# Tabulating V instead of U by pair of adapters, and spreading the token ids with one matmul

**Trace summary.** One profiled execution on the slowest core, in us unless ns is written; L12 is line 12 of the kernel. 1 busy time (PEld: TensorE's weight loads), 2 busy tenths in 40 slices (PEclk: granted clock), 3 DMA queues, 4 the chain that ended last, 5 costly groups with the idle time before them and its releaser, 6 DMA issues.

```text
span 173.9 us, 6429 instructions
## 1 busy us (share of the span) xinstructions
PE 166.7 (96%) x2360; PEld 128.1 (74%) x2360; DVE 89.8 (52%) x213; ACT 48.6 (28%) x97; POOL 82.3 (47%) x194
## 2 busy tenths in 40 slices
PE   5899799999999999999999999999999999999992
PEld 5878357677878687777868786888688777868761
DVE  4285856879935455365618362645455371508010
ACT  2235136207302331150306022302322160304021
POOL 4502777775737363635556363837463044306200
PEclk9999999999999999999999999999999999999999
DMA  4699942204444195338415830763194249006406
GB/s 139 229 348 330 267 170 90 55 26 138 124 126 128 39 292 190 123 122 299 169 44 170 313 122 23 224 258 128 54 307 154 106 123 340 19 0 239 127 4 241
DMA packets 16161, 27.82 MB, mean 160 GB/s; under 512 B 3858, under 2 KB 3986, under 8 KB 16146
## 3 DMA queue, kind: packets, MB, share of 16 engines
q1 hardware_dynamic: 13842, 22.39, 39.9%
q0 software_dynamic: 2304, 5.25, 8.6%
HBM read 18.85 MB, written 8.78 MB: 159 GB/s over the span
## 4 chain that ended last, share of the span: by engine, by line
PE 84%; SPq 5%; DMA 5%; issue 1%; DVE 1%; DVEq 1%; ACT 1%
PE o_ps L739 60%; PE y_ps L739 12%; PE z_ps L739 8%; DMA wt_sb<-in_L_cond_Wt_dram 5%; PE p_ps L739 2%; SPq L227 2%; SPq L230 1%; SPq L237 1%; SPq L235 1%; DVEq L668 1%; DVE u_tab L541 0%; DVE cross_all L541 0%; SPq L240 0%; ACT cross L388 0%; SPq L242 0%
## 5 line engine op out<-in xcount | busy, mean ns | idle before, releaser
L739 PE MATMUL o_ps<-g,yy 128*128 128x512 f32 x384 | 92.1, 395 | 0.0
L739 PEld LDWEIGHTS o_ps<-g,yy 128*128 128x128 f32 x384 | 70.8, 188 | 16.1 <-issue 0.8
L337 POOL COPY u_sel<-u_tab 128x64 f32 x128 | 27.6, 239 | 49.6 <-PE z_ps L739 47.5
L316 POOL DMA_INDIRECT w_all<-in_L_cond_weights_dram,w_rows x32 | 31.7, 990 | 13.0 <-issue 10.6
L635 DVE COPY y_all<-y_ps 128x512 f32<-128x512 f32 x32 | 20.6, 686 | 15.9 <-PE y_ps L739 15.9
L676 DVE COPY o_sb<-o_ps 128x512 f32<-128x512 f32 x15 | 9.7, 686 | 34.6 <-PE o_ps L739 34.6
L422 ACT ACTIVATE yy<-y_all 128x512 fp32r<-128x512 f32 x32 | 19.7, 633 | 18.5 <-DVE y_all L635 18.2
L642 DVE TENSOR_TENSOR yy<-y_all,yy 128x512 fp32r<-128x512 f32 x32 | 20.9, 691 | 3.1 <-ACT yy L422 2.7
L325 POOL DMA_INDIRECT v_sel<-v_table,v_rows x16 | 18.0, 1125 | 6.3 <-issue 6.3
L441 ACT ACTIVATE o_sb<-o_ps 128x512 f32<-128x512 f32 x16 | 8.7, 595 | 37.9 <-PE o_ps L739 37.9
L668 DVE COPY w_sel<-w2T 64x64 f32 x64 | 12.6, 196 | 13.0 <-issue 7.9
(11 more groups left out here) (115 smaller groups left out, 105.1 us busy)
## 6 DMA issues: line engine op xcount, KB each, us to landing
x_raw<-in_x_dram SPq DMA_DIRECT2D x16, 512.0 KB, 4.2
out_dram<-o_sb SPq DMA_DIRECT2D x14, 512.0 KB, 4.0
w_sb<-in_L_cond_W_dram SPq DMA_DIRECT2D x4, 256.0 KB, 3.6
wb_sb<-in_L_cond_W_base_dram SPq DMA_DIRECT2D x4, 256.0 KB, 5.9
wp_sb<-in_L_cond_Wp_dram SPq DMA_DIRECT2D x2, 512.0 KB, 7.8
wt_sb<-in_L_cond_Wt_dram SPq DMA_DIRECT2D x1, 1024.0 KB, 8.9
out_dram<-o_sb SPq DMA_DIRECT2D x4, 256.0 KB, 2.2
w_all<-in_L_cond_weights_dram,w_rows POOLq DMA_INDIRECT x32, 2.5
```

The source lines that it names most:

```text
L316: pool.indirect_dma_start(out=w3_all[:, j, :], out_offset=None, in_=w3_flat, in_offset=bass.IndirectOffsetOnAxis(ap=w3_rows[:, j:j + 1], a ...
L337: nc.gpsimd.tensor_copy(u_sel[u][:, :, b, RANK * part:RANK * part + RANK], u_tab[:, :, bass.ds(e, 1), :].rearrange("p k a r -> p k (a r)") ...
L739: return nc.tensor.matmul(dst, lhsT, rhs, start=start, stop=stop)
```

**Starting point.**

| | before |
|---|---|
| time, median of 3 runs | 176.65 us (176.42 to 176.67) |
| time of the profiled execution | 176.03 us |
| its span, first to last instruction | 173.9 us |
| TensorE matmul (PE) busy | 166.7 us, 96% |
| VectorE (DVE) / ScalarE (ACT) / GpSimd (POOL) busy | 89.8 / 48.6 / 82.3 us |
| chain that ended last, share of PE | 84% |
| share of DMA in that chain | 5%, all of it wt_sb |
| granted TensorE clock | 1.00 throughout |

**Task.**

```python
x = x + L0(x)      # each line: x is (64, 64, 512), 64 batch entries
x = x + L1(x)
x = x + einsum('bct,bcd->bdt', x, W2[tok2])   # one of 8 64x64 matrices for each entry
x = x + einsum('bct,bcd->bdt', x, W3[tok3])   # one of 200
# L0: e = tok0[b] of 4
h = einsum('bsi,ji->bsj', x, Wt)
z = einsum('bsj,brj->bsr', h, A[e])           # rank 16
l = einsum('bsr,bor->bso', z, B_w[e])
L0 = einsum('bsi,oi->bso', x, W_base) + einsum('bso,po->bsp', l, Wp) * scaling[e]
# L1: f = tok1[b] of 7 that occur, in tables of 8
L1 = einsum('btd,od->bto', x, W) + einsum('btr,bor->bto', einsum('btd,brd->btr', x, A1[f]), Bm[f]) * scalings[f]
```

**Modification.** The term of the pair moves from U to V. U's table shrinks to 4 + 8 blocks; V's table grows to 512 + 128 rows and is made on chip by four matmuls of 32 rows by 128 columns (the tile `cross` against `v1`), added to `v0g1` by VectorE. `v0T` now holds the high and low parts side by side, so a product with both parts takes two matmuls for each chunk instead of three. U0 and V0 are transposed together from one tile, `vu`. The ids are loaded on ScalarE's DMA queue as four single rows, and a matmul with ones writes them to all partitions. In the load order the blocks 2 and 3 of w_base go behind w_t. The first 12 gathers of W3 instead of 17 are made in the setup, six of them ahead of `plus_wb(2)`; then 4 in each turn instead of 3. The second quad has tiles of its own for W2 and W3.

```diff
-W3_FIRST = 17
-W3_TURN = 3
+W3_FIRST = 12
+W3_TURN = 4
...
-        v_table = nc.dram_tensor("v_table", [R0 + R1, D], F32, kind="Internal").ap()
+        v_table = nc.dram_tensor("v_table", [EF * RANK + R1, D], F32, kind="Internal").ap()
...
+        ids_row = sb("ids_row", [1, 4, BATCH], I32)
+        ids_f = sb("ids_f", [1, 4, BATCH])
+        ones_row = sb("ones_row", [1, PART])
...
+        vu = sb("vu", [PART, D])
+        v0T = sb("v0T", [PART, KC, 2, R0], F32R)
...
-        cross_all = sb("cross_all", [PART, E1, E0, RANK])
-        cross = sb("cross", [PART, 2, EF * RANK], F32R)
-        v0g1 = sb("v0g1", [R0, D])
-        u_tab = sb("u_tab", [PART, KC, E0 + EF, RANK])
+        cross = sb("cross", [PART, 2, R0])
+        v0g1 = sb("v0g1", [PART, D])
+        v_tab = sb("v_tab", [PART, E1 // 2, D])
+        u_tab = sb("u_tab", [PART, KC, E0 + E1, RANK])
...
-            sp.dma_start(ids[:, 3, :], e3_ids.partition_broadcast(PART)).then_inc(e3_in, 16)
             for h in range(2):
                 sp.dma_start(wp_sb[:, 2 * h:2 * h + 2, :], wp_rows[:, 2 * h:2 * h + 2, :]).then_inc(wp_in[h], 16)
             sp.dma_start(s0_sb[:, :], s0.partition_broadcast(PART)).then_inc(b0_in, 16)
             sp.dma_start(b0_sb[:, :, :, :], b0.rearrange("e (p s) r -> p e s r", s=KC)).then_inc(b0_in, 16)
-            for k in range(2, KC):
-                load_wb(k)
             sp.dma_start(a1_sb[:, :], a1.rearrange("f r d -> (f r) d")).then_inc(a1_in, 16)
             sp.dma_start(a0_sb[:, :], a0.rearrange("e r d -> (e r) d")).then_inc(a0_in, 16)
             sp.dma_start(w2_sb[:, :, :], w2.rearrange("e (a j) d -> (e a) j d", j=W2J)).then_inc(w2_in, 16)
             sp.dma_start(wt_sb[:, :, :], w_t.rearrange("(c p) d -> p c d", p=PART)).then_inc(wt_in, 16)
+            for k in range(2, KC):
+                load_wb(k)
             sp.dma_start(s1_sb[:, :], s1.partition_broadcast(PART)).then_inc(b1_in, 16)
             sp.dma_start(b1_sb[:, :, :, :], b1.rearrange("e (p s) r -> p e s r", s=KC)).then_inc(b1_in, 16)
-            for n, t in enumerate((e0_ids, e1_ids, e2_ids)):
-                rows = PART if n < 2 else 1
-                sp.dma_start(ids[0:rows, n, :], t.partition_broadcast(rows)).then_inc(ids_in, 16)
...
-            sp.dma_start(v_table[R0:, :], v1[:, :]).then_inc(table_out, 16)
-            sp.wait_ge(setup_act, ACT_DONE["v0g1"])
-            sp.dma_start(v_table[0:R0, :], v0g1[:, :]).then_inc(table_out, 16)
+            sp.dma_start(v_table[EF * RANK:, :], v1[:, :]).then_inc(table_out, 16)
+            sp.wait_ge(setup_dve, DVE_DONE["v_3"])
+            sp.dma_start(v_table[0:EF * RANK, :].rearrange("(g p) d -> p g d", p=PART), v_tab[:, :, :]).then_inc(table_out, 16)
...
-                        for part, e in ((0, (code >> at) & (E0 - 1)), (1, ((code >> at) & (EF - 1)) + E0)):
+                        for part, e in ((0, (code >> at) & (E0 - 1)), (1, ((code >> (at + 2)) & (E1 - 1)) + E0)):
...
+            pool.wait_ge(rows_set, 1)
+            gather_w3(range(0, W3_FIRST // 2))
             for k in range(2, KC):
                 plus_wb(k)
-            pool.wait_ge(rows_set, 1)
-            gather_w3(range(0, W3_FIRST - 2))
+            gather_w3(range(W3_FIRST // 2, W3_FIRST - 1))
             pool.wait_ge(code_set, 1)
-            pool.wait_ge(setup_act, ACT_DONE["u0"])
-            pool.wait_ge(setup_dve, DVE_DONE["up_3"])
+            pool.wait_ge(setup_act, ACT_DONE["gu1"])
             place_u(0, 0)
-            gather_w3(range(W3_FIRST - 2, W3_FIRST))
-            pool.wait_ge(table_out, 32)
-            pool.wait_ge(v_rows_set, 4)
+            gather_w3(range(W3_FIRST - 1, W3_FIRST))
...
+            for n, t in enumerate((e0_ids, e1_ids, e2_ids, e3_ids)):
+                act.dma_start(ids_row[:, n, :], t.partition_broadcast(1)).then_inc(ids_in, 16)
...
+                link(nc.vector.scalar_tensor_tensor(out=ef_ids[:, 0, :], in0=ids[:, 1, :], scalar=float(E0 - 1),
+                                                    in1=ids[:, 0, :], op0=ALU.mult, op1=ALU.add))
...
+            dve.wait_ge(ids_in, 64)
+            nc.vector.memset(ones_row[:, :], 1.0).then_inc(ids_f_set, 1)
+            nc.vector.tensor_copy(ids_f[:, :, :], ids_row[:, :, :]).then_inc(ids_f_set, 1)
             find_row_shift()
+            dve.wait_ge(ids_spread, 1)
+            nc.vector.tensor_copy(ids[:, :, :].rearrange("p n b -> p (n b)"), o_ps[3][:, PART:PART + 4 * BATCH]).then_inc(ids_set, 1)
+            find_w3_rows()
...
-            add_w3(0)
             dve.wait_ge(setup_dve, DVE_DONE["w2T"])
             dve.wait_ge(code_set, 1)
             place_w2(0)
-            dve.wait_ge(setup_act, ACT_DONE["gu1"])
-            for k in range(KC):
-                read(f"up_{k}", u_tab[:, k, E0:, :].rearrange("p (f e) r -> p f e r", f=E1),
-                     bank_of(f"up_{k}").rearrange("p (f e r) -> p f e r", f=E1, e=E0),
-                     gu1[:, k, :, :].unsqueeze(2).to_broadcast([PART, E1, E0, RANK]), ALU.add)
+            dve.wait_ge(setup_act, ACT_DONE["v0T"])
+            vuT = bank_of("vuT").rearrange("p (k m r) -> p k m r", k=KC, m=2)
+            read("vuT", v0T[:, :, 1, :], vuT[:, :, 0, :], v0T[:, :, 0, :].bitcast(F32), ALU.subtract)
+            scale(E1, b1_in, b1_sb, b1_by, s1_sb)
+            dve.wait_ge(ident2_set, 2)
+            add_w3(0)
+            copy("cross", cross_sum[:, :], bank_of("cross")[:, R0:2 * R0])
+            dve.wait_ge(setup_dve, DVE_DONE["cross_lows"])
+            read("cross", cross_sum[:, :], bank_of("cross")[:, 0:R0], cross_sum[:, :], ALU.add)
+            dve.wait_ge(setup_dve, DVE_DONE["cross"])
+            nc.vector.tensor_tensor(cross[:, 0, :], cross_sum[:, :], is_e[:, :].to_broadcast([PART, R0]),
+                                    ALU.mult).then_inc(setup_dve, 1)
+            dve.wait_ge(setup_dve, DVE_DONE["cross_even"])
+            nc.vector.tensor_tensor(cross[:, 1, :], cross_sum[:, :], cross[:, 0, :],
+                                    ALU.subtract).then_inc(setup_dve, 1)
+            place_w2(1, w2_next)
+            dve.wait_ge(setup_act, ACT_DONE["v0g1"])
+            read("v0g1", v0g1[0:R0, :], bank_of("v0g1")[0:R0, :], v0g1_low[:, :], ALU.add)
+            add_w3(1, w3_next)
+            find_v_rows()
+            dve.wait_ge(setup_act, ACT_DONE["v0g1_both"])
+            for g in (2, 1, 0, 3):
+                read(f"v_{g}", v_tab[:, g, :], bank_of(f"v_{g}"), v0g1[:, :], ALU.add)
...
+                if c == 1:
+                    pe.wait_ge(ids_f_set, 2)
+                    mm(o_ps[3][:, PART:PART + 4 * BATCH], ones_row[:, :], ids_f[:, :, :].rearrange("p n b -> p (n b)"),
+                       True, True).then_inc(ids_spread, 1)
+            pe.wait_ge(ids_set, 1)
...
-            free_bank("u0T")
+            free_bank("vu")
             pe.wait_ge(b_scaled, 1)
             pe.wait_ge(setup_dve, DVE_DONE["a0T"])
             pe.wait_ge(setup_act, ACT_DONE["wpT_2"])
             pe.wait_ge(wt_in, 16)
             for s in range(KC):
-                mm(bank_of("u0T")[0:R0, :], b0_now[:, s, :, :].rearrange("p e r -> p (e r)"), wpT[:, s, :],
+                mm(bank_of("vu")[0:R0, :], b0_now[:, s, :, :].rearrange("p e r -> p (e r)"), wpT[:, s, :],
                    s == 0, s == KC - 1)
-                last = mm(bank_of("u0T")[R0:, :], a0T[:, s, :], wt_sb[:, s, :], s == 0, s == KC - 1)
+                last = mm(bank_of("vu")[R0:, :], a0T[:, s, :], wt_sb[:, s, :], s == 0, s == KC - 1)
             last.then_inc(setup_ps, 1)
+            free_bank("gu1T")
+            pe.wait_ge(setup_dve, max(DVE_DONE["a1T"], DVE_DONE["wb_low_1"]))
+            gu1T_part(range(0, 2))
+            free_bank("vuT")
+            pe.wait_ge(setup_act, ACT_DONE["vu"])
+            flip("vuT", vu, KC)
+            pe.wait_ge(setup_dve, DVE_DONE["wb_low_3"])
+            gu1T_part(range(2, KC)).then_inc(setup_ps, 1)
...
-            free_bank("gu1T")
-            pe.wait_ge(setup_dve, DVE_DONE["a1T"])
-            gu1T_part(range(0, 2))
-            free_bank("v0T")
-            pe.wait_ge(setup_act, ACT_DONE["v0"])
-            flip("v0T", v0, KC, R0)
-            gu1T_part(range(2, KC)).then_inc(setup_ps, 1)
             free_bank("cross")
-            pe.wait_ge(setup_dve, DVE_DONE["v0T"])
-            product(bank_of("cross")[:, 0:R1], lambda a, k: v0T[:, a, k, :, :].rearrange("p t r -> p (t r)"),
-                    lambda b, k: a1T[:, b, k, :]).then_inc(setup_ps, 1)
+            pe.wait_ge(setup_dve, DVE_DONE["vuT"])
+            for k in range(KC):
+                both = (0, v0T[:, k, :, :].rearrange("p h r -> p (h r)"), 2 * R0)
+                high = (1, v0T[:, k, 0, :], R0)
+                for a, rhs, n in ((high, both) if k == KC - 1 else (both, high)):
+                    last = mm(bank_of("cross")[:, 0:n], a1T[:, a, k, :], rhs, k == 0 and a == 0, k == KC - 1 and a == 0)
+            last.then_inc(setup_ps, 1)
+            free_bank("gu1")
```

(161 more changed lines are left out.)

21 lines of the change are left out of this document (7 added, 14 removed), and 4 rows, old and new, of the table ORDER.

**After the run.** Faster: a run takes 1.6% less time than it did.

| | before | after |
|---|---|---|
| time, median (4 runs each) | 176.53 us (175.89 to 176.67) | 173.41 us (173.09 to 173.91) |
| ratio after / before | | 0.9839, 95% interval 0.9801 to 0.9878 |
| span of the profiled execution | 173.9 us | 171.6 us |
| TensorE busy | 166.7 us | 165.2 us |
| TensorE waits for the product with w_t | 0.5 us | none |

By the interval the kernel got faster by 1.2 to 2.0%, that is 2.2 to 3.5 us. The two spans differ by 2.3 us. The turns themselves did not change: from the first `reduce` to the end of the span it is 173.9 - 42.17 = 131.7 us before and 171.6 - 39.77 = 131.8 us after. All of the gain was made in the setup.

The account below looks back on a forecast made before the run. TensorE was taken to bound the kernel, almost without a gap once w_t has landed. Net matmul work 2.7 + earlier start 1.2 - VectorE 0.4 = 3.5 us gave 173.1 us, between 171.8 and 175.4 us.

Parts of the forecast that it names:

- the larger term: Setup on TensorE: matmul work removed less work added, net 2.7 us, against 1.2 us for the earlier start.
- The turns stay the same: Turns, from 42.17 us on: they keep the same matmuls, so the time moves with the start of the first reduce.
- Matmuls removed and added, net 2.7 us: TensorE in the setup: 2.2 + 0.3 + 1.0 + 0.5 us removed, 0.9 + 0.4 us added.
- The product with w_t starts 1.2 us earlier: Setup: w_t lands some 1.5 us earlier; TensorE's waits of 0.7 us (wpT copy) and 0.5 us (w_t) are taken.
- VectorE takes back 0.4 us: VectorE places W2, splits V0 and scales B ahead of the v1 transposes; TensorE waits there, costing 0.4 us.
- The ways to lose: Setup: late w_base blocks hold TensorE 5 us, ending at 178.1 us; or float32 matmuls run serially, 175.6 us.
- The other fear: V's table on TensorE: the four float32 matmuls run one after another, losing about 2.5 us, time 175.6 us.
- the term for the early start: Start of TensorE's product with w_t: 1.2 us gained from waits of 0.7 and 0.5 us.

**Why the prediction was right.**

The kernel went from 176.53 to 173.41 us, inside the forecast of 171.8 to 175.4 us and 0.3 us from its 173.1 us. The main cause is the one that was forecast as the larger term: TensorE, which has almost no slack in the setup once w_t has landed, has less to multiply there. From the start of the product with w_t to the first `reduce` of the turns it needed 22.39 us before and 19.99 us after, and the rest of the kernel took the same 131.7 to 131.8 us in both. Two runs show that this is the cause. With eight matmuls of the size of the old product with the pair table put back, and nothing else changed, the stretch was 22.03 us. That kernel took 175.61 us, but this median mixes two levels: 174.34 us in the six executions with a mean granted clock of 0.998 or more, and 176.24 us in the four with 0.989 or 0.990, so the cause rests on the stretch and not on that time. With the id path (the ids spread by a matmul) and the order of loads undone, so that only the tables and what goes with them were left of the change, the stretch was 19.98 us, once the 1.70 us of lower clock in it are taken off, and the two executions at full clock took 173.64 and 173.68 us.

Point by point:

- **The turns stay the same.** Right, within 0.1 us.
- **Matmuls removed and added, net 2.7 us.** Nearly right. Within the stretch the work fell by 2.85 us. The parts were 0.44 us for the cross product (0.5 forecast), 0.91 us for V0 times g1 (1.0), and 2.57 us less 1.07 us for the pair term (2.5 less 0.9). The four 32-row float32 matmuls did work at once: they are eight records of 0.59 to 0.70 us each, and the next matmul starts 1.07 us after the first of them; the product with w_t, whose records ran in pairs, started one pair every 0.43 us. The Trainium skill, in "TensorE: Matmul & The Clock Gate", Part 3 on packing small matmuls, has four 32-row tiles at once as 3.07 times as fast. By the traces eight such records at 0.43 us each would be an estimated 3.4 us, 3.2 times the 1.07 us; by this estimate the trace agrees. What the sum put too low was the id matmul: it and the wider transpose were booked at 0.4 us, while the matmul alone took 1.07 us in the profiled execution, and 0.69 us in two others. It also stands ahead of the stretch and not in it. The wider transpose cost nothing (0.35 us to the next start, 0.39 us before).
- **The product with w_t starts 1.2 us earlier.** This step failed. Its premise held: the transfer landed at 18.3 us instead of 19.7 (though not by the order of loads alone). But the product started at 19.78 us in both traces, because TensorE was not free sooner. The new id path stands ahead of all of g01: the matmul, a copy out of PSUM and the rows of W3 came before VectorE's first cast of w_base, and g01 started at 10.25 us instead of 8.52. The prediction priced the id matmul as a piece of work, and never followed what waits behind it. With the ids loaded by broadcasts again g01 started at 8.52 us and the product at 18.39 us, so 1.39 us earlier. With the loads of w_base back ahead of w_t and the id matmul kept, w_t landed at 18.7 us, TensorE started at 19.08 us without waiting for it, and the kernel took 173.44 us, the same within its spread: TensorE's backlog hid the transfer. Only with the ids by broadcasts as well did w_t land as late as before, at 19.9 us. So the 1.5 us that the prediction gave to the order of loads were not the work of that order alone.
- **VectorE takes back 0.4 us.** Right in kind. After the change TensorE's transposes of v1 waited 0.22 us for VectorE to scale B, and the stretch lost 2.85 - 2.40 = 0.45 us in all. With the ids by broadcasts and the product at 18.39 us the wait was 0.90 us, so that of 1.39 us only 0.73 were left at the first `reduce`. The earlier start is only a part of this: with the eight matmuls put back the product began at 18.58 us, and the wait was 0.39 us.
- **The ways to lose.** The prediction feared that the late blocks of w_base, behind six gathers on GpSimd, would hold TensorE. After the change they didn't: GpSimd was done with the gathers and waited 1.68 us for the first late block to land. With the ids by broadcasts the chain that ended last did run through them: the gathers began at 12.06 us instead of 9.93, since the rows of W3 were worked out later, GpSimd reached the block at 19.65 us, and VectorE stood idle for 0.92 us before it. How much of the longer wait for B this idle time caused was not tested by itself. The other fear, that the four float32 matmuls run one after another, did not come true.

In sum the forecast had 2.7 + 1.2 - 0.4 = 3.5 us. The traces have 2.4 + 0.0 = 2.4 us, the second number already net of the wait for B, and the timed medians 3.1 us, in an interval of 2.2 to 3.5. The closeness of the predicted 173.1 us is therefore partly luck: the term for the early start was 1.2 us too large, and the timed difference came out above that of the two traces. For 0.5 us of that the profiled execution of the kernel before is the reason: it took 176.03 us, less than its median of 176.53. How much of the early start an execution gets varies. The trace with the eight matmuls, whose program is the same up to 33 us, began the product at 18.58 us, the whole 1.2 us earlier. The four timed executions of the kernel after had spans of 171.2 to 171.6 us, the profiled one 171.6; as the rest took 131.7 to 131.9 us in every trace, an estimate from these spans is that none of them got more than 0.4 us. The three traces with the id matmul started g01 at 9.06, 9.53 and 10.25 us, the three with broadcasts at 8.52, 8.52 and 8.58 us, so the id path costs 0.5 to 1.7 us there. What sets this size was not tested, and the times of the kernels can't resolve what of it reaches the end.

**What to carry to other kernels.**

Where one engine has no idle time, count its work in the stretch that nothing else bounds: it comes back nearly one for one, as both removing matmuls (2.85 us of work, 2.40 us of time) and adding them (1.86 and 2.04 us) did here. A small instruction early in the program is not priced by its duration but by everything behind it that waits for it and for what is made from it; follow that through the other engines' program order before an earlier transfer is booked as a gain. And when two changes move the same start, take the later of the two, not their sum. Last, look at the granted clock of every execution before a difference of medians is read: a median of ten rose by 2.2 us here, near the 2.0 expected, by mixing two levels.

**What the runs showed of the hardware.**

- **A wait can cost twice.** With the id path and the order of loads undone, in one trace, TensorE sat idle for 1.92 us ahead of the product with w_t, and the granted clock then stood at 0.53 and 0.62 for the next 4 us; the product took 5.35 us instead of 3.65. The kernel before had its idle time there in three pieces of 0.28, 0.68 and 0.51 us between 16.6 and 19.8 us, and kept 1.00. The Trainium skill, in "TensorE: Matmul & The Clock Gate", Part 1, has the gate fall to 1.2 GHz when TensorE has been idle; the trace agrees. In the kernel after TensorE did not wait there at all. With the eight matmuls put back four of ten executions had a mean granted clock of 0.989 or 0.990, like the 0.990 of this one; they have no trace, so where their clock fell was not seen.
- **The pace of the first transposes changes at another time in each execution.** The transposes of W followed each other every 0.21 us and later every 0.11 us, though the granted clock reads 1.00 from 5 to 9 us in both traces below. In the trace of the kernel after, the quick pace began behind the id matmul at 8.08 us; in the trace with the eight matmuls all of them were quick, from 5.10 us on, and the id matmul took 0.69 us:

```profile
5.10 0.27 PE L804 MATMUL y_ps<-ident,w_sb 128*128 128x128 f32 x1
5.21 0.27 PE L804 MATMUL p_ps<-ident,w_sb 128*128 128x128 f32 x1
...
6.07 0.69 PE L756 MATMUL o_ps<-ids_f,ones_row 1*128 1x256 f32 x2
```

  So g01 started at 9.06 us there instead of 10.25. The same page and part say that the time at which the clock rises varies from run to run. The time of the change of pace varies so in these two traces; that it is that rise is not shown, since the granted clock reads 1.00 throughout. This goes with the scatter in the start of the product with w_t; it was not tested by itself.
